# First norm's mean folded into Wk, its scale applied where the products of X are evicted, in a fused hypergraph and attention kernel

**Profile.** One profiled execution on the slowest core, in us unless ns is written; L12 is line 12 of the kernel. 1 busy time (PEld: TensorE's weight loads), 2 busy tenths in 40 slices (PEclk: granted clock), 3 DMA queues, 4 the chain that ended last, 5 costly groups with the idle time before them and its releaser, 6 DMA issues.

```text
span 830.6 us, 15326 instructions
## 1 busy us (share of the span) xinstructions
PE 799.1 (96%) x5632; PEld 742.7 (89%) x5632; DVE 716.9 (86%) x1797; ACT 530.6 (64%) x1004; POOL 181.6 (22%) x156
## 2 busy tenths in 40 slices
PE   6979999999999999999999999999999999999985
PEld 5778999989899898989989899998989989898985
DVE  5796998989899898988989899898989989898776
ACT  3557467594765858577485757759576675857643
POOL 1410122121121312022131112212112131202210
PEclk9989999999999999999999999999999999999998
DMA  5460613408062260706217081450707135020001
GB/s 170 142 127 13 104 50 77 102 1 165 14 109 70 67 113 1 165 14 108 72 34 132 14 148 31 86 94 14 151 15 118 62 75 104 1 64 14 27 1 51
DMA packets 150571, 60.66 MB, mean 73 GB/s; under 512 B 119264, under 2 KB 137824, under 8 KB 150496
## 3 DMA queue, kind: packets, MB, share of 16 engines
q1 hardware_dynamic: 148640, 57.59, 33.4%
q10 hardware_dynamic: 1856, 2.10, 0.8%
HBM read 51.26 MB, written 8.42 MB: 72 GB/s over the span
## 4 chain that ended last, share of the span: by engine, by line
PE 62%; ACT 23%; POOL 6%; DVE 5%; issue 3%; DMA 1%; ACTq 0%; POOLq 0%; DVEq 0%
PE ps L1209 55%; POOL square_sum L473 6%; ACT expo L605 5%; ACT hid L639 4%; ACT hid_hi L637 4%; ACT square L650 3%; ACT expo L610 3%; ACT att_hi L616 2%; PE ps L1286 2%; PE ps L1311 2%; DMA adj_sb<-in_adj_dram 1%; PE ps L1330 1%; ACT z L629 1%; PE ps L1222 1%; DVE resid L961 0%
## 5 line engine op out<-in xcount | busy, mean ns | idle before, releaser
L1209 PE MATMUL ps<-node_hi,inc 128*128 128x256 f32 (+1 forms) x496 | 80.6, 284 | 2.9 <-ACT node_hi L655 2.9
L482 POOL TENSOR_TENSOR rstd<-var_eps,minus_half 128x4 f32<-128x4 f32 x16 | 24.0, 1500 | 260.4 <-DVE var_eps L951 260.4
L1209 PE MATMUL ps<-node_lo,inc 128*128 128x256 f32 x496 | 79.1, 282 | 0.0
L756 DVE TENSOR_TENSOR att_lo<-expo,att_hi 128x512 fp32r<-128x512 f32 x64 | 73.7, 1187 | 4.2 <-ACT att_hi L616 3.7
L589 ACT ACTIVATE incT<-adjT 128x2048 fp32r<-128x2048 f32 x15 | 28.8, 1917 | 71.6 <-issue 71.6
L1209 PEld LDWEIGHTS ps<-node_hi,inc 128*128 128x128 f32 x496 | 68.5, 191 | 3.4 <-ACT node_hi L655 3.2
L1209 PEld LDWEIGHTS ps<-node_lo,inc 128*128 128x128 f32 x496 | 68.1, 190 | 0.0
L1209 PE MATMUL ps<-wk_hi,XT_hi 128*128 128x260 f32 (+1 forms) x256 | 65.5, 337 | 1.0 <-DVE XT_lo L756 1.0
L1209 PE MATMUL ps<-wk_hi,XT_lo 128*128 128x260 f32 (+1 forms) x256 | 66.0, 339 | 0.0
L1209 PE MATMUL ps<-wk_lo,XT_hi 128*128 128x260 f32 (+1 forms) x256 | 65.4, 337 | 0.0
L553 ACT ACTIVATE edge_hi<-ps,Be 128x256 fp32r<-128x256 f32 x128 | 51.7, 471 | 20.6 <-PE ps L1209 11.8
(11 more groups left out here) (169 smaller groups left out, 2355.9 us busy)
## 6 DMA issues: line engine op xcount, KB each, us to landing
adj_sb<-in_adj_dram SPq DMA_DIRECT2D x16, 1024.0 KB, 5.2
adj_blocks<-in_adj_dram SPq DMA_DIRECT2D x56, 256.0 KB, 6.3
x_sb<-in_x_dram SPq DMA_DIRECT2D x16, 512.0 KB, 6.6
out_dram<-out_sb SPq DMA_DIRECT2D x16, 512.0 KB, 3.2
square<-in_adj_dram SPq DMA_DIRECT2D x16, 256.0 KB, 5.1
square_sum<-Dn_rows SPq DMA_DIRECT2D x16, 256.0 KB, 3.2
adjT<-in_L_gnn_W_dram ACTq DMA_DIRECT2D x2, 512.0 KB, 6.4
Dn_rows<-Dn_turned SPq DMA_DIRECT2D x64, 0.5 KB
```

Source lines behind the costliest of these rows:

```text
L756: eng.tensor_tensor(dst, src, high.bitcast(f32), ALU.subtract).then_inc(done, 1)
L1209: last = eng.matmul(dst[:, 0:width], stationary, moving, start=(n == 0), stop=(n == len(terms) - 1))
```

**Old kernel.**

| | before |
|---|---|
| median of 3 runs | 833.41 us |
| profiled execution | 832.38 us |
| its span | 830.6 us |
| TensorE matmul busy | 799.1 us (96%) |
| TensorE weight load busy | 742.7 us (89%) |
| VectorE busy | 716.9 us (86%) |
| ScalarE busy | 530.6 us (64%) |
| GpSimd busy | 181.6 us (22%) |
| granted TensorE clock, mean | 0.992 |
| a body (50 us from 400 us on): TensorE busy | 49.68 us |

**Computes.**

```python
def _layernorm(x, axis=-1, eps=1e-05):
    m = jnp.mean(x, axis=axis, keepdims=True)
    v = jnp.var(x, axis=axis, keepdims=True)
    return (x - m) / jnp.sqrt(v + eps)
...
h = jax.nn.relu(hypergraph_conv(x, adj, W1, b1))
h = layer_norm(h, gamma, beta)
y = hypergraph_conv(h, adj, W2, b2)
return y + x
...
Xw = X @ Wv + bv
sj = Xw @ aw[:d, 0]
si = Xw @ aw[d:, 0]
e = jax.nn.leaky_relu(sj[:, None, :] + si[:, :, None] + ab[0], negative_slope=0.2)
alpha_matrix = A * jnp.exp(e)
transition = alpha_matrix / (jnp.sum(alpha_matrix, axis=-1, keepdims=True) + 1e-12)
H = jnp.zeros(X.shape[:-1] + (d,), dtype=X.dtype)
Xk = X
for k in range(Wk.shape[0]):
    H = H + Xk @ Wk[k] + bk[k]
    Xk = jnp.einsum('bij,bjd->bid', transition, Xk)
return jax.nn.relu(H)
...
x = _layernorm(x + _L0_gnn_ref(x, adj, ...), axis=-1)
x = _layernorm(x + _L1_gnn_ref(x, adj, ...), axis=-1)
```

**Change tried.** The mean of the first norm is linear, so it is taken out of the weights: each column of Wk (and of the score columns, Wv times aw) has its mean over the input features subtracted once, in the set-up. TensorE makes the sums with a matrix of ones, GpSimd subtracts. TensorE then transposes the plain residual sum, without waiting for the norm. The norm's scale, one number per row, is applied where z2, the scores, z1 and z0 leave PSUM. X itself, which the last addition needs, is made by ScalarE alone, in four tiles, into one of two buffers in turn, so that the copy (`keep_X`) is gone. In the last body two of the three tiles of the hop before come behind the transposes.

```diff
         def kept_X(r):
-            return X if r == B - 1 else X_kept
+            return X_pair[:, r % 2, :, :]
...
             def power_sum(s):
                 eng.wait_ge(sum_moments, 6 * (s + 1))
+                wait(eng, X_ready, 4 * s)
+                wait(eng, z0_ready, 4 * s)
...
+            def centre_wk(n):
+
+                k = hops[n][0]
+                eng.wait_ge(wk_mean_ready, 1)
+                w = wk_raw[:, k * DT:(k + 1) * DT, :]
+                eng.tensor_tensor(w, w, wk_mean[:, k, :].unsqueeze(1).to_broadcast([P, DT, D]),
+                                  ALU.subtract).then_inc(wk_centred, 1)
...
                 add_squares(0)
                 power_hidden(0)
+                centre_wk(0)
+                centre_wk(1)
+                wk_low(0)
+                centre_wk(2)
+                wk_low(1)
+                wk_low(2)
                 power_sum(0)
...
             def normalise_X(r):
                 eng.wait_ge(shift0_ready, r + 1)
-                for t in (0, 1):
-                    eng.activation(X[:, t, :], resid[:, t, :], ACT.Identity, bias=shift0[:, t:t + 1],
+                wait(eng, relu_added, r - 1)
+                for t in range(NT):
+                    eng.activation(X_pair[:, r % 2, t, :], resid[:, t, :], ACT.Identity, bias=shift0[:, t:t + 1],
                                    scale=rstd0[:, t:t + 1]).then_inc(X_ready, 1)
...
-            def keep_X(r):
-                eng.wait_ge(X_ready, 4 * (r + 1))
-                wait(eng, relu_added, r)
-                eng.activation(X_kept, X, ACT.Copy).then_inc(X_copied, 1)
...
-                    eng.activation(z2_hi[:, t, 0:D], ps[:, 4 + t, 0:D], ACT.Copy).then_inc(z2_hi_ready, 1)
+                    eng.activation(z2_hi[:, t, 0:D], ps[:, 4 + t, 0:D], ACT.Copy,
+                                   scale=rstd0[:, t:t + 1]).then_inc(z2_hi_ready, 1)
...
-                eng.activation(z1[:, t, :], ps[:, Z10_BANKS[t], 0:D], ACT.Copy).then_inc(z1_ready, 1)
+                eng.activation(z1[:, t, :], ps[:, Z10_BANKS[t], 0:D], ACT.Copy,
+                               scale=rstd0[:, t:t + 1]).then_inc(z1_ready, 1)
...
-                normalise_X(r)
                 split_edges(s, 0)
                 split_XT(r)
+                normalise_X(r)
                 split_turn(s)
                 split_z2(r)
...
                 copy_z1(r, 3)
-                keep_X(r)
...
             def z2_low(r):
 
                 eng.wait_ge(z2_psum, 4 * (r + 1))
-                eng.tensor_copy(score_i[:, :], ps[:, 4:4 + NT, D + 2]).then_inc(score_i_ready, 1)
+                eng.wait_ge(shift0_ready, r + 1)
+                eng.tensor_tensor(score_i, ps[:, 4:4 + NT, D + 2], rstd0[:, :], ALU.mult).then_inc(score_i_ready, 1)
+                eng.tensor_tensor(scores[:, 0, :], ps[:, 4:4 + NT, D], rstd0[:, :], ALU.mult).then_inc(scores_scaled, 1)
                 wait(eng, leaky_ready, 4 * r)
-                eng.tensor_scalar(bias_j[:, :], ps[:, 4:4 + NT, D], score_dots[:, 3:4], None,
+                eng.wait_ge(scores_scaled, r + 1)
+                eng.tensor_scalar(bias_j[:, :], scores[:, 0, :], score_dots[:, 3:4], None,
                                   ALU.add).then_inc(bias_j_ready, 1)
                 for t in range(NT):
                     eng.wait_ge(z2_hi_ready, 4 * r + t + 1)
-                    low(z2_lo[:, t, :], ps[:, 4 + t, 0:D], z2_hi[:, t, 0:D], z2_lo_ready)
+                    eng.scalar_tensor_tensor(z2_lo[:, t, :], ps[:, 4 + t, 0:D], rstd0[:, t:t + 1],
+                                             z2_hi[:, t, 0:D].bitcast(f32), ALU.mult, ALU.subtract).then_inc(z2_lo_ready, 1)
...
-                eng.tensor_tensor(z0_of(r)[:, t, :], ps[:, Z10_BANKS[t], D:2 * D], bk_row[:, :], ALU.add).then_inc(z0_ready, 1)
+                if r == B - 1:
+                    wait(eng, X_ready, 4 * (r + 1))
+                eng.scalar_tensor_tensor(z0_of(r)[:, t, :], ps[:, Z10_BANKS[t], D:2 * D], rstd0[:, t:t + 1], bk_row[:, :],
+                                         ALU.mult, ALU.add).then_inc(z0_ready, 1)
...
                 hidden_low(0)
                 constant_dots()
+                weight_dots(0, 0)
                 hidden_norm(0)
+                weight_dots(0, 1)
                 hidden_out(0)
-                weight_dots(0)
-                weight_dots(1)
-                split_dots()
+                weight_dots(1, 0)
                 edges2(0)
                 make_incidence(1)
                 x_low(1)
+                weight_dots(1, 1)
                 sum_degrees(1, (0, 1))
                 residual_sum(0)
+                centre_dots()
+                split_dots()
...
-                normalise_X(r)
                 edges(s)
...
             def transpose_X(r):
-                eng.wait_ge(X_ready, 4 * (r + 1))
+
+                eng.wait_ge(sum_ready, 4 * (r + 1))
                 for d in range(DT):
                     for t in range(NT):
-                        last = eng.transpose(ps[:, XT_BANKS[d], tile(t)], X[:, t, tile(d)], ident[:, :])
+                        last = eng.transpose(ps[:, XT_BANKS[d], tile(t)], resid[:, t, tile(d)], ident[:, :])
                     last.then_inc(XT_psum, 1)
...
                 sum_squares(0)
+                sum_wk()
                 gather2(0)
...
                 if last_hop:
-                    last_hop_product(r - 1, (2, 3) if first_layer else (1, 2, 3))
+                    last_hop_product(r - 1, (2, 3) if first_layer else (1,))
+                if r == 0:
+                    sum_dots()
                 transpose_X(r)
                 if first_layer:
                     scatter1(s)
+                else:
+                    last_hop_product(r - 1, (2, 3))
```

More of the change, by code:

```diff
@@ L119, in resnorm_hypergraph_attention_kernel @@
         X_pair = sb("X_pair", [P, 2, NT, D])
-        X = X_pair[:, 0, :, :]
-        X_kept = X_pair[:, 1, :, :]
         XT_hi = sb("XT_hi", [P, DT, C], f32r)
@@ L156, in resnorm_hypergraph_attention_kernel @@
         rstd0 = sb("rstd0", [P, NT])
-        score_i = sb("score_i", [P, NT])
+        scores = sb("scores", [P, 2, NT])
+        score_i = scores[:, 1, :]
         bias_j = sb("bias_j", [P, NT])
@@ L185, in resnorm_hypergraph_attention_kernel @@
         ones_wide = expo[:, 2, 0:P]
+        wk_mean = hid[:, 2:4, :].rearrange("p a n -> p (a n)")[:, 0:K * D].rearrange("p (k d) -> p k d", d=D)
         ps = ctx.enter_context(nc.psum_tensor("ps", [P, 8, 512], f32))
@@ L196, in resnorm_hypergraph_attention_kernel @@
         W1_BANKS = [4, 5, 6, 7]
+        WK_SUM_BANKS = [0, 1]
+        DOT_BANK = 6
         SI_BANK = 3
@@ L247, in resnorm_hypergraph_attention_kernel @@
         w2_split = sem("w2_split")
+        wk_sums_psum = sem("wk_sums_psum")
+        wk_mean_ready = sem("wk_mean_ready")
+        wk_centred = sem("wk_centred")
+        dot_sums_psum = sem("dot_sums_psum")
+        scores_scaled = sem("scores_scaled")
         wk_hi_ready = sem("wk_hi_ready")
@@ L307, in resnorm_hypergraph_attention_kernel @@
         X_ready = sem("X_ready")
-        X_copied = sem("X_copied")
         XT_hi_ready = sem("XT_hi_ready")
@@ L352, in samples @@
             finish(B - 1)
-        DOT_STEPS = 2 + 4 + 1 + 8 + 4
+        DOTS_RAW = 2 + 4 + 1 + 8
+        DOT_STEPS = DOTS_RAW + 1 + 4
         hops = ((2, wk2_hi, wk2_lo, 0), (1, wk10_hi, wk10_lo, 0), (0, wk10_hi, wk10_lo, D))
@@ L454, in prepare_resid @@
                 eng.wait_ge(x_loaded, 16 * (s + 1))
+                wait(eng, XT_psum, 2 * s)
                 wait(eng, X_ready, 4 * s)
@@ L484, in power_sum, with wk_low @@
                 eng.tensor_tensor(shift0[:, :], neg_mean0[:, :], rstd0[:, :], ALU.mult).then_inc(shift0_ready, 1)
+            def centre_wk(n):
[4 more added lines that the diff above has]
+                                  ALU.subtract).then_inc(wk_centred, 1)
+            def wk_low(n):
+                k, hi, lo, c0 = hops[n]
+                eng.wait_ge(wk_hi_ready, n + 1)
+                eng.tensor_tensor(lo[:, :, c0:c0 + D], wk_raw[:, k * DT:(k + 1) * DT, :],
+                                  hi[:, :, c0:c0 + D].bitcast(f32), ALU.subtract).then_inc(wk_lo_ready, 1)
             def layer0():
@@ L535, in copy_w2, with mean_wk @@
                     eng.activation(w2_plain[:, t, :], half(W2T_BANK, t), ACT.Copy).then_inc(w2_plain_ready, 1)
+            def mean_wk():
+                eng.wait_ge(wk_sums_psum, 1)
+                eng.activation(hid[:, 2:4, :].rearrange("p a n -> p (a n)")[:, 0:K * D],
+                               ps[:, WK_SUM_BANKS[0]:WK_SUM_BANKS[1] + 1, :].rearrange("p b n -> p (b n)")[:, 0:K * D],
+                               ACT.Copy, scale=1.0 / D).then_inc(wk_mean_ready, 1)
             def split_wk():
-                eng.wait_ge(wk_loaded, 16)
-                for k, hi, lo, c0 in hops:
+                for n, (k, hi, lo, c0) in enumerate(hops):
+                    eng.wait_ge(wk_centred, n + 1)
```

(44 more changed lines are left out.)

**Effect.** Slower: a run takes 1.6% more time than it did.

The changed kernel takes 846.98 us (846.12 to 847.47, 4 runs) against 833.44 us before: the ratio is 1.0162, with a 95% interval of 1.0145 to 1.0180. It is slower, by 13.5 us, and the predicted range ended at 842.5 us. The profiled execution took 846.73 us, with a span of 844.9 us.

The account below looks back on a forecast made before the run. TensorE, busy 96% of the span, was taken to bound the kernel, with a side chain level with it. 833.4 + 6.8 (15 bodies) - 1.0 (first body) = 839.2, given as 839.0 us; 8 in 10 between 834.5 and 842.5 us.

Parts of the forecast that it names:

- Delays on the side chain: In each of 15 two-layer bodies, a chain ends level with TensorE's sum of squares; anything added is paid in full.
- What ScalarE's scales cost: Four scaled z2 evictions add 0.32 us per body, and two scaled z1 copies ahead of the squares up to 0.16 us.
- 0.18 us of slack: ScalarE's wait for the spread scores after evicting z2, subtracted from the added delay in each body.
- The term per body, 0.45 us: Side chain grows 0.3 to 0.6 us per body, 0.45 at the middle; over 15 bodies 6.8 us.
- one more small operation ahead of bias_j: bias_j follows two small operations instead of one, adding about 0.15 us per body.
- 1.0 us gained in the first body: The transposes' wait shrinks, but VectorE still has work before the scatter can start, so only 1.0 us is gained.
- TensorE's new sums: Set-up sums of Wk fall where TensorE waits for the hidden norm: cost 0.
- The last body, 0: The reordered hop ends in the same wait for XT_lo, with four scaled evictions behind it: 0 change.
- The way to the other side: First body gives back 5 us and the chain absorbs most of 0.45 us per body: 830.5 us; faster by over 0.3%: 0.10.
- the transposes' 3.6 us: TensorE's total wait ahead of the transposes before the change, nearly all of it in the first body.

**Why the prediction was right in its direction and wrong in its size.**

The forecast was 839.0 us, with a range up to 842.5 us; the kernel took 846.98 us against 833.44 us. The main cause of the 13.5 us is scaling at the evictions: in every body it makes TensorE wait for products that VectorE and ScalarE take out of PSUM later than before. That is 8.6 us of the 14.3 us by which the span grew. With every product of X left unscaled the later bodies took 49.19 us again (49.20 before, 49.82 with the change) and the kernel 838.3 us. The second cause is once only: 5.3 us in the first body, 4.1 us of them because GpSimd's centring and splitting of Wk ran beside VectorE. With Wk split early and not centred the first body took 49.65 us in place of 53.71 us, and the kernel 843.5 us. With both out it took 833.9 us, a ratio of 1.0006 (0.9997 to 1.0016) to the kernel before.

- **Delays on the side chain are paid by TensorE: right, but mostly not at the sum of squares.** The side chain runs from bias_j over the z2 evictions, the attention inputs and the squares to GpSimd's additions, which before ended just when TensorE's sum of squares began. The forecast let the delays reach TensorE there. TensorE's idle time ahead of it did grow, from 1.6 to 2.9 us in all, but that is 0.09 us of the 0.62 us per body. The largest part, 0.36 us, is lost sooner: the hidden layer's first product is written where z2 stood in PSUM, and has to wait until VectorE has made the low part of z2, on the same chain. TensorE's weight loads wait there for 5.0 us in 14 bodies, where they had no wait before. Another 0.12 us are lost behind the sum of squares, where the first hop waits for z0. That the direction came out right does not show that the path was.
- **What ScalarE's scales cost: right in size.** The forecast was 4 x 0.08 us for the z2 evictions, less 0.18 us of slack, and up to 0.16 us for two z1 copies: 0.14 to 0.30 us. With ScalarE's scales alone left out of the changed kernel, the body was 0.26 us shorter (843.0 us). From the start of one operation to the start of the next, a z2 eviction and a z1 copy both went from 263 to 356 ns: 93 ns for a scale that is one number per row. The Trainium skill's page "ScalarE: Activation LUTs", under "What ACT_TABLE_LOAD costs", states that each such pointer operand adds about 93 ns; the trace agrees, for z2 and for z1. The lengths of the single operations (391 to 475 ns, 408 to 576 ns) overlap with their neighbours and would give 84 and 168 ns.
- **The term per body, 0.45 us: too small.** It held the scales and one more small operation ahead of bias_j. Its terms add up to 0.29 to 0.45 us, so 0.45 us was their top and not their middle, and it came as near as it did with some luck. It missed two things. The residual addition on GpSimd waits until X is normalised, and the change normalises X later; so the addition fell beside VectorE's turn_lo, which took 2.06 us for 1.29 us. Held back until bias_j was there, it gave back 0.22 us per body (843.9 us). And the z0 evictions on VectorE grew from 408 to 469 ns, for which the first hop waits behind each sum of squares: 5.0 us in all against 3.1 us. Over 14 bodies the term was 6.3 us in the forecast and 8.6 us on the chip.
- **1.0 us gained in the first body: wrong, and the largest miss.** It measured 5.3 us lost. The prediction looked at what the transposes no longer waited for, and at TensorE's new sums, which did fall into idle time. It did not ask where GpSimd's six new or moved operations on 128x512 tiles would fall. They ran from 44 to 57 us, beside the VectorE chain that ends the wait of the transposes and of the scatter. The scatter started 3.9 us later after the first sum of squares than before (27.5 us against 23.6 us). With GpSimd's part moved early this fell to 23.7 us.
- **The rest of the first body, 1.2 to 1.3 us, is for the most part the clock, as far as rows can tell.** It stayed when Wk was split early, and 0.8 us of it is the scatter: 5.13 us then, 4.33 us before. The idle time of TensorE, 3.2 us, used to lie in front of the eight transposes, which ran at a clock of 0.50 for 1.6 us; the scatter then ran at 0.87. Now 4 us of idle time lie between the transposes and the scatter, and the scatter runs at 0.65 to 0.67: 5.1 to 5.6 us for 4.3 us. No run isolates the clock from the rest of that stretch, so this share is read from the rows and not shown by an edit. The other 0.4 us or so lie ahead of the scatter and behind it and are not explained.
- **The last body, 0: nearly right.** From the last sum of squares to the end it took 0.66 us more (55.42 against 54.76 us). With everything unscaled and Wk split early it took 54.68 us, and with Wk split early alone 55.42 us. So the reordered hop gave at most 0.1 us, and the scaled evictions cost the rest.
- **The way to the other side** needed 5 us back in the first body and a chain that absorbs its delay. Neither came: the first body lost as much as it was to give, and the delays did not hide one another. ScalarE's scales and the moved addition, 0.26 and 0.22 us alone, gave 0.45 us together (839.5 us).

What stays open: the single effects on a body were measured by leaving them out of the changed kernel, so their sizes hold for that order of work. With all scales left out the period was 49.19 us although the addition on GpSimd still ran beside turn_lo. Its 0.22 us are thus a cost only while the scaled evictions use up the slack, and TensorE's own work is the floor at 49.2 us. In the first body the run that split Wk early also left the centring out, so how much of the 4.1 us each of them carries was not measured.

**What to carry to other kernels.**

Before work is moved off a wait, see which wait comes next on the same engine: here the transposes' 3.6 us were in one place only, and the next wait took their place. A side chain that ends level with the bottleneck engine turns tenths of a microsecond added to it into time, on every pass; count the passes first. Look at every place where that engine needs something of the chain, and not only at its end: here the first was a PSUM bank to be written again, which had 0.2 us to spare before and none after, and the wait showed in the rows of the weight loads and hardly in those of the matmuls. On an engine whose operations overlap, read a price from start to start. And price what a change moves on GpSimd by what VectorE does at that moment, not by whether GpSimd has idle time.

**What the runs showed of the hardware that was not expected.**

VectorE's operations with two inputs in SBUF, and its degree sums, slowed by up to 3.6 times beside GpSimd's tensor operations: 1.22 to 2.31 us, 0.42 to 1.51 us, 0.69 to 1.34 and 1.65 us. GpSimd slowed less, 1.29 us at best to 2.27 us for the same centring, and 2.39 to 2.90 us for the addition. The Trainium skill's page "SBUF — State Buffer", under "Who interferes with whom", says that a VectorE instruction with two SBUF inputs contends with a GpSimd instruction that reads SBUF, and that the ports they share are an exclusive lock. The trace agrees: a reduction with one input (0.42 us) beside GpSimd's work, and two PSUM reads with one SBUF operand (0.88 us), of which the first began beside it, kept their lengths. Who pays differs: one product that started 0.03 us behind GpSimd's first centring kept its 0.42 us, and that centring took 1.59 us.

The z1 copies grew by 168 ns in their own length (408 to 576 ns) and by 93 ns from start to start (263 to 356 ns). The second is what the engine lost.

TensorE's granted clock fell to 0.50, the lower level of 1.2 GHz, after some 3 us without work, and was not back at once: eight transposes took 1.97 us behind 3.2 us without work, and 1.04 us in the later bodies, without such a wait. The scatter behind 4.3 us without work ran at a mean of 0.67. Where the idle time lies, ahead of a short piece of work or a long one, changed what it cost.
